# The rotary stage of a one-core kernel: scores on four 32-row tiles, rotation on GpSimd, a new order of work

**Profiler page.** The page is one execution under the profiler, slowest core; times in us unless marked ns, Lnnn a source line. Parts: engine busy times, 40 slices in busy tenths (PEclk is TensorE's granted clock), DMA queues, the critical chain, the costliest instruction groups (busy, mean ns, idle before and its releaser), DMA issues. The chain is left out here.

```text
span 4594.4 us, 154154 instructions
## 1 busy us (share of the span) xinstructions
PE 3932.2 (86%) x54127; PEld 2711.4 (59%) x54127; DVE 3217.9 (70%) x10489; ACT 2439.8 (53%) x7206; POOL 1554.8 (34%) x2220
## 2 busy tenths in 40 slices
PE   5669999999999658888888888888888866988897
PEld 5646666666666535666666666666666654433344
DVE  5845555555555657898888888888888965665556
ACT  2335555555555435665655565655655631555552
POOL 1326666666666410222222222222222223111112
PEclk9989999999999989998989899989988985999996
DMA  3000000000000021212122211212121211000001
GB/s 96 0 0 1 1 0 0 0 0 0 0 0 1 18 59 31 43 41 42 30 41 43 41 30 41 43 41 41 30 43 41 43 34 38 1 0 0 0 0 37
DMA packets 344604, 109.32 MB, mean 24 GB/s; under 512 B 288040, under 2 KB 332608, under 8 KB 344000
## 3 DMA queue, kind: packets, MB, share of 16 engines
q1 hardware_dynamic: 336160, 97.35, 10.0%
q10 hardware_dynamic: 7840, 3.85, 0.4%
HBM read 53.96 MB, written 47.19 MB: 22 GB/s over the span
## 5 line engine op out<-in xcount | busy, mean ns | idle before, releaser
L632 POOL TENSOR_SCALAR soft_probs<-soft_probs,soft_inv 128x128 f32<-128x128 f32 (+1 forms) x1024 | 763.0, 763 | 414.8 <-DVE soft_inv L669 414.8
L1275 ACT COPY delta_featT<-delta_ps_f 128x512 f32<-128x512 f32 x1024 | 575.4, 616 | 574.9 <-PE delta_ps_f L1390 573.1
L1390 PE MATMUL delta_ps_f<-const_ident,delta_feat_k 128*128 128x128 f32 x2048 | 442.0, 299 | 239.3 <-issue 225.5
L728 ACT ACTIVATE soft_probs<-soft_ps_s,soft_neg_max 128x128 f32<-128x128 f32 (+1 forms) x1024 | 416.3, 421 | 304.8 <-DVE soft_neg_max L683 304.3
L1114 DVE SCALAR_TENSOR_TENSOR delta_feat_q<-delta_y_q 128x256 f32<-128x256 f32 x1024 | 473.6, 463 | 21.8 <-ACT delta_y_k L1301 21.8
L1121 DVE TENSOR_TENSOR delta_feat_k<-delta_y_k 128x256 f32<-128x256 f32 x1024 | 438.4, 428 | 0.0
L1213 DVE TENSOR_TENSOR delta_products<-delta_solved,delta_coeff 128x31 f32<-128x31 f32 (+15 forms) x992 | 354.1, 357 | 110.0 <-ACT delta_y_k L1301 57.0
L1390 PE MATMUL delta_ps_f<-const_ident,delta_feat_q 128*128 128x128 f32 x2048 | 412.1, 285 | 15.3 <-issue 15.3
L1390 PEld LDWEIGHTS delta_ps_f<-const_ident,delta_feat_k 128*128 128x128 f32 x2048 | 234.6, 146 | 313.3 <-issue 245.7
L1375 PE MATMUL delta_ps_j<-w_delta_qkvb,delta_hT 128*128 128x512 f32 x768 | 398.2, 628 | 1.0 <-ACT delta_hT L1292 0.5
L1211 DVE TENSOR_TENSOR delta_solved<-delta_solved,delta_products 128x31 f32<-128x31 f32 (+15 forms) x992 | 393.2, 396 | 3.5 <-PE delta_ps_f L1390 0.2
(11 more groups left out here) (266 smaller groups left out, 8642.6 us busy)
## 6 DMA issues: line engine op xcount, KB each, us to landing
scratch_gram<-delta_gram SPq DMA_DIRECT2D x256, 68.0 KB, 4.3
delta_lanes<-scratch_gram SPq DMA_DIRECT2D x32, 544.0 KB, 4.3
scratch_solved<-delta_solved SPq DMA_DIRECT2D x32, 512.0 KB, 5.1
delta_inverse<-scratch_solved SPq DMA_DIRECT2D x256, 64.0 KB, 2.2
scratch_before<-residual SPq DMA_DIRECT2D x32, 128.0 KB, 1.8
residual<-scratch_before SPq DMA_DIRECT2D x8, 512.0 KB, 10.4
scratch_after<-residual SPq DMA_DIRECT2D x256, 16.0 KB, 1.4
residual<-scratch_after SPq DMA_DIRECT2D x32, 128.0 KB, 2.1
```

The lines of the kernel that those rows point to most:

```text
L632: pool.tensor_scalar(probs[w][:, i, cols], probs[w][:, i, cols], inv[w][:, i, j:j + 1], None, ALU.mult).then_inc(probs_ready, 1)
L728: mm = act.activation(probs[w][:, i, cols], halves(ps_s[g % 2])[:, i, cols], ACT.Exp, bias=neg_max[w][:, i, j:j + 1], accum_out=sums[w][:, ...
L1275: act.copy(featT[i][:, :, :].rearrange("p n (c s) -> p c n s", c=2)[:, :, :, 0:L], ps_f[i][:, :].rearrange("p (c n s) -> p c n s", c=2, s= ...
L1390: mm = pe.transpose(ps_f[i][:, at:at + P], feat[n][:, unit % RING, half, :], const["ident"][:, :])
```

**Starting point.**

| what | us |
|---|---|
| time, median of 3 runs (4599.49 to 4600.72) | 4600.12 |
| time of the profiled execution | 4596.19 |
| span of the profiled execution | 4594.4 |
| stretch 4060 to 4300 of the rotary stage, 240 us: PE busy | 214.91 |
| same stretch: DVE busy | 142.43 |
| same stretch: ACT busy | 125.75 |
| same stretch: POOL busy | 40.01 |
| same stretch: granted TensorE clock, share of full | 1.00 |

**Task.**

```python
q = jax.nn.silu(x @ Wq)
k = jax.nn.silu(x @ Wk)
v = x @ Wv
q, k, v = (split(q), split(k), split(v))      # 16 heads of 8 columns
q = _rope(q)                                  # t * cos + rot(t) * sin
k = _rope(k)
energy = jnp.einsum('bhnd,bhmd->bhnm', q, k)
energy = energy * jnp.tril(jnp.ones((n, n)))  # no softmax
out = jnp.einsum('bhnm,bhmd->bhnd', energy, v)
out = out.transpose(0, 2, 1, 3).reshape(b, n, EMBED)
gate = jax.nn.sigmoid(x @ Wg1 @ Wg2)
out = out * gate
out = (out - mu) / jnp.sqrt(var + EPS) * ln_w + ln_b
return out @ Wo
```

**Change tried.** Heads 4g to 4g+3 lie in rows 32g to 32g+31 of the turned queries and keys. The new code makes four masked copies of the queries instead of 16 (copy r keeps the r-th head of every group of four, by the new table `own_of_four`), straight from PSUM. A score matmul then takes the 32 rows of one group and the 128 columns of one tile, at tile position (32g, 0), and group g writes bank g; the four groups follow one another in the innermost loop. There are 16 such matmuls a tile, with one signal at their end. The units now run with g fastest: all of tile 0, then all of tile 1. `ps_s` grows from two banks to four; `ps_t` and `ps_o` shrink from two banks to one. The products with the sine and the sum of the rotation move from VectorE to GpSimd. The turning of the queries and keys, the masked copies and the turning of the normalized input move to the end of the step before, and the turning back of tile 0 into the step of its own attention. `xn` has one buffer, `qkT` two. The diff, without the semaphore names, blank lines and the longer removed bodies (they are in the code above):

```diff
-        qkT = sb("qkT", [P, 2, S])
-        q_head = [sb(f"q_head{g}", [P, PER, S]) for g in range(G)]
+        qkT = [sb(f"qkT{u}", [P, 2, S]) for u in range(2)]
+        q_own = [sb(f"q_own{u}", [P, PER, S]) for u in range(2)]
         kv = sb("kv", [P, H, PAD])
-        sm = [sb(f"sm{u}", [P, PER, P]) for u in range(2)]
+        sm = [sb(f"sm{g}", [P, PER, P]) for g in range(G)]
         oT = sb("oT", [P, TB, G, P])
         y, yn, yT = sb("y", [P, TB, D]), sb("yn", [P, TB, D]), sb("yT", [P, S])
-        ps_m, ps_p = bank("ps_m"), bank("ps_p")
-        ps_t = [bank(f"ps_t{u}") for u in range(TB)]
-        ps_s = [bank(f"ps_s{u}") for u in range(2)]
-        ps_o = [bank(f"ps_o{j}") for j in range(TB)]
+        ps_m, ps_p, ps_t, ps_o = bank("ps_m"), bank("ps_p"), bank("ps_t"), bank("ps_o")
+        ps_s = [bank(f"ps_s{g}") for g in range(G)]
...
-            def step(s, u, live):
+            def rope(item, w, j):
+                half = R // 2
+                pool.wait_ge(silu_ready, count(item, TB, j + 1))
+                pool.tensor_tensor(heads(by_cos[:, j, :]), heads(silu[:, j, :]), angles("rope_cos", j, 0, R), ALU.mult).then_inc(cos_ready, 1)
+                for first, other in ((0, half), (half, 0)):
+                    pool.tensor_tensor(heads(by_sin[:, j, :])[:, :, first:first + half], heads(silu[:, j, :])[:, :, other:other + half],
+                                       angles("rope_sin", j, first, first + half), ALU.mult).then_inc(sin_ready, 1)
+                pool.wait_ge(cos_ready, count(item, TB, j + 1))
+                pool.wait_ge(sin_ready, count(item, 2 * TB, 2 * (j + 1)))
+                if begun(item - 2):
+                    pool.wait_ge(kv_done, count(item - 2))
+                pool.nop(nofuse=True)
+                pool.tensor_tensor(qk[w][:, j, :, :].rearrange("p c d -> p (c d)"), by_cos[:, j, :], by_sin[:, j, :], ALU.add).then_inc(qk_ready, 1)
+            def step(s, u, live):
+                if live(1):
+                    rope(s - 1, 1 - u, 0)
+                if live(3):
+                    ln_rstd(pool, mv2, spread2[:, :], rstd2[:, :], const["neg_half"][:, 0:TB], ln2_done, rstd2_done, s - 3)
                 if live(0):
                     ln_rstd(pool, mv, spread[:, :], rstd[:, :], const["neg_half"][:, 0:TB], ln_done, rstd_done, s)
...
+                if live(1):
+                    rope(s - 1, 1 - u, 1)
             pipelined(pool, B, LAG, step)
         @block.vector
         def _(dve):
             dve.wait_ge(blank, 2)
-            def queries_and_keys(item, w, j):
+            def queries_and_keys(item, j):
                 dve.wait_ge(sig_ready, count(item, TB, j + 1))
                 if begun(item - 1):
-                    dve.wait_ge(cos_ready, count(item - 1, TB))
-                if begun(item - 1):
-                    dve.wait_ge(sin_ready, count(item - 1, 2 * TB))
+                    dve.wait_ge(qk_ready, count(item - 1, TB))
                 dve.tensor_tensor(silu[:, j, :], sig[:, j, :], ps_p[:, 0:2 * D], ALU.mult).then_inc(silu_ready, 1)
...
             def gated(item, w, j):
                 dve.wait_ge(back_turned, count(item, TB, j + 1))
                 if begun(item - 1):
                     dve.wait_ge(yn_ready, count(item - 1, TB))
-                dve.tensor_tensor(heads(y[:, j, :]), ps_t[j][:, :].rearrange("p (h c) -> p h c", c=PAD)[:, :, 0:R],
+                dve.tensor_tensor(heads(y[:, j, :]), ps_t[:, :].rearrange("p (h c) -> p h c", c=PAD)[:, :, 0:R],
                                   heads(gate[w][:, j, :]), ALU.mult).then_inc(y_ready, 1)
...
+            def mask(item, j, g):
+                n = G * j + g
+                if g == 0:
+                    dve.wait_ge(s_done, count(item, TB, j + 1))
+                if n >= G or begun(item - 1):
+                    dve.wait_ge(pv_done, UNITS * item + (n - G + 1))
+                dve.tensor_tensor(sm[g][:, :, :], ps_s[g][:, :].rearrange("p (h t) -> p h t", h=PER),
                                   const["causal"][:, :].unsqueeze(1).broadcast_to([P, PER, P]), ALU.mult).then_inc(sm_ready, 1)
-            def step(s, u, live):
+            def state(item):
+                dve.wait_ge(kv_done, count(item))
+                if begun(item - 1):
+                    dve.wait_ge(pv_done, count(item - 1, UNITS))
+                dve.tensor_tensor(kv[:, :, :], ps_m[:, :].rearrange("p (h c) -> p h c", c=PAD),
+                                  const["own_head"][:, :].unsqueeze(2).broadcast_to([P, H, PAD]), ALU.mult).then_inc(kv_ready, 1)
+            def step(s, u, live):
+                if live(2):
+                    mask(s - 2, 0, 0)
+                    state(s - 2)
+                    mask(s - 2, 0, 1)
                 if live(3):
-                    gated(s - 3, 1 - u, 0)
                     gated(s - 3, 1 - u, 1)
-                if live(0):
-                    ln_stats(dve, tiles(residual, s), stats, mv, ln_done, s)
+                if live(2):
+                    mask(s - 2, 0, 2)
+                if live(1):
+                    queries_and_keys(s - 1, 0)
+                if live(2):
+                    mask(s - 2, 0, 3)
                 if live(3):
                     dve.wait_ge(y_ready, count(s - 3, TB))
                     ln_stats(dve, y, stats2, mv2, ln2_done, s - 3)
...
+                if live(0):
+                    ln_stats(dve, tiles(residual, s), stats, mv, ln_done, s)
+                if live(1):
+                    queries_and_keys(s - 1, 1)
+                if live(3):
+                    dve.wait_ge(rstd2_done, count(s - 3, 2))
+                    if begun(s - 4):
+                        dve.wait_ge(yt_turned, count(s - 4))
+                    ln_apply(dve, yn, y, mv2, rstd2, yn_ready)
+                if live(2):
+                    mask(s - 2, 1, 0)
+                    mask(s - 2, 1, 1)
+                    gated(s - 2, u, 0)
+                    mask(s - 2, 1, 2)
+                    mask(s - 2, 1, 3)
+                if live(0):
+                    dve.wait_ge(rstd_done, count(s, 2))
+                    if begun(s - 1):
+                        dve.wait_ge(xt_turned, count(s - 1))
+                    ln_apply(dve, xn, tiles(residual, s), mv, rstd, xn_ready)
+                if live(3):
+                    x = tiles(residual, s - 3)
+                    dve.wait_ge(o_done, count(s - 3))
+                    dve.tensor_tensor(x, x, ps_m[:, 0:S].rearrange("p (j d) -> p j d", j=TB), ALU.add).then_inc(added, 1)
             pipelined(dve, B, LAG, step)
         @block.scalar
         def _(act):
             act.wait_ge(blank, 2)
-            def split_heads(item, g):
-                if begun(item - 1):
-                    act.wait_ge(s_done, count(item - 1, UNITS, TB * (g + 1)))
+            def split_heads(item, w):
+                act.wait_ge(qk_turned, count(item))
+                if begun(item - 2):
+                    act.wait_ge(pv_done, count(item - 2, UNITS))
+                src = ps_t[:, :].rearrange("p (c t) -> p c t", c=2)
+                act.copy(qkT[w][:, :, :], src)
                 for r in range(PER):
-                    h = PER * g + r
-                    mm = act.activation(q_head[g][:, r, :], qkT[:, 0, :], ACT.Copy, scale=const["own_head"][:, h:h + 1])
-                mm.then_inc(head_ready, 1)
+                    mm = act.activation(q_own[w][:, r, :], src[:, 0, :], ACT.Copy, scale=const["own_of_four"][:, r:r + 1])
+                mm.then_inc(qkt_ready, 1)
             def projected(item, w, j):
...
                 act.copy(v_pad[w][:, j, :, 0:R], heads(ps_p[:, 2 * D:3 * D]))
                 act.activation(sig[:, j, :], ps_p[:, 0:2 * D], ACT.Sigmoid).then_inc(sig_ready, 1)
...
+            def outputs(item, j):
+                act.wait_ge(pv_done, count(item, UNITS, G * (j + 1)))
+                if begun(item - 1):
+                    act.wait_ge(back_turned, count(item - 1, TB, j + 1))
+                act.copy(oT[:, j, :, :], ps_o[:, :].rearrange("p (g t) -> p g t", g=G)).then_inc(ot_ready, 1)
+            def step(s, u, live):
                 if live(1):
                     projected(s - 1, 1 - u, 0)
                 if live(2):
-                    split_heads(s - 2, 1)
-                    split_heads(s - 2, 2)
+                    outputs(s - 2, 0)
+                if live(1):
+                    projected(s - 1, 1 - u, 1)
                 if live(3):
                     act.wait_ge(yt_turned, count(s - 3))
                     if begun(s - 4):
...
                     act.activation(yT[:, :], ps_m[:, 0:S], ACT.Identity, bias=weight["rot_ln_b"][:, 0:1],
                                    scale=weight["rot_ln_w"][:, 0:1]).then_inc(yt_ready, 1)
                 if live(2):
...
+                    outputs(s - 2, 1)
+                if live(1):
+                    split_heads(s - 1, 1 - u)
+                if live(0):
+                    act.wait_ge(xt_turned, count(s))
+                    if begun(s - 1):
```

(184 more changed lines are left out.)

17 lines of the change are left out of this document (2 added, 15 removed).

**After the run.** New time over old: 0.9844, so faster.

The changed kernel takes 4525.44 us (median of 4 runs, 4524.33 to 4536.40) against 4599.81 us for the kernel before beside it. The ratio is 0.9844 with a 95% interval of 0.9827 to 0.9861, so 74 us or 1.6% faster.

A forecast was written before the change was run, and what follows sets the result against it. The prediction took no engine as full and a loop of waits as the bound: five legs, named as 16 to 17.5 us, taken as 16.8. Saving 2.4 us on some 32 items, 77 us, gave 4523 us, range 4470 to 4580.

The forecast's parts named there:

- a loop of waits: Rotary stage: no engine is full and waits set the period, 16 to 17.5 us an item, taken as 16.8.
- scores of tile 0, until VectorE starts: First leg of an item's loop: the scores of tile 0 on TensorE, put at 1.2 to 1.9 us.
- masks of tile 0, state, gating, silu product: Second leg of an item's loop: masks, state and gating on VectorE, put at 4.2 us.
- last values of tile 0, second projection, sigmoid, silu product: Third leg of an item's loop: last values, second projection, sigmoid and product, put at 3.2 us.
- normalization, masks of tile 1, second gating: Fourth leg of an item's loop: normalization and four masks of tile 1 with the second gating, put at 3.8 us.
- last values of tile 1, copies at the end of the step: Fifth leg of an item's loop: last values, output copy, query copy and four masked copies, put at 3.5 us.
- way to the other side: TensorE idle about 3 us each step, clock lower, its work over 20 us an item: about 4640 us; slower 0.15.
- The work of the engines: Per item: TensorE falls to 11 to 13 us, ScalarE by about 5, VectorE keeps about 9.6, GpSimd rises to about 7.
- The rotation: Sine products and sum leave VectorE for GpSimd, taking near 1.8 us an item off VectorE.
- The saving: Rotary stage: 2.4 us saved on each of some 32 items, 77 us in all, so 4523 us.

**Why the prediction was right, and where its steps were off.**

**The outcome.** The kernel became faster, 4599.8 to 4525.4 us, since the 16 small products of a tile run on four row tiles side by side and TensorE is no longer the full engine (busy 214.9 of 240 us before, 183.4 after). With the scores put back at full height, a signal for each group, and all else of the change kept, the kernel took 4633.9 us; it leaves out the separation of the groups, so only its time is read. So the row tiles are worth 108 us there, and without them the new order, the four masked copies and the rotation on GpSimd cost 35 us against the kernel before (4598.4 beside it). What the new order adds once the row tiles are there was not measured. Sixteen score products took 1.17 us at full clock where four products of full height took 3.60, 3.1 times as long. The Trainium skill gives 3.07 times for four row tiles with 512 columns (TensorE: Matmul & The Clock Gate, section "Measured speedup vs the span model"); the trace agrees, here with 128 columns a product.

**The period of the loop.** The prediction held that no engine would be full and that a loop of waits would set the period, and this is what the timeline shows. It took 16.8 us an item; measured are 17.07 in the mean, as items of 16.85 and about 17.3 take turns. That the sum came so near is in part luck, as its legs show beside the shorter items (us):

| leg | put at | measured, idle time filled, full clock | measured, changed kernel |
|---|---|---|---|
| scores of tile 0, until VectorE starts | 1.2 to 1.9 | 1.34 | 2.25 |
| masks of tile 0, state, gating, silu product | 4.2 | 4.08 | 4.65 |
| last values of tile 0, second projection, sigmoid, silu product | 3.2 | 2.75 | 2.75 |
| normalization, masks of tile 1, second gating | 3.8 | 3.28 | 3.27 |
| last values of tile 1, copies at the end of the step | 3.5 | 3.92 | 3.93 |
| sum | 15.9 to 16.6 | 15.37 | 16.85 |

The terms of the prediction add up to 15.9 to 16.6 us, not to the 16 to 17.5 that it named, and the 16.8 that it took lies above what they give. It was 1.4 us above what the loop takes at full clock, and this stood in for the 1.5 us of the lower clock, which the sum had left out.

**The step that failed: the clock.** The prediction put a fall of the granted clock, in some 3 us of idle time at the end of each step, only into its way to the other side, and priced it at 4640 us, with the whole of TensorE's work at the lower level. The fall does happen, in a kernel that nevertheless became faster, and in every item from the fifth on. In the item read, behind 2.1 us of idle time the granted clock is 0.58 of full speed, so mostly the lower level (1.2 GHz), for 3.9 us in which TensorE is busy throughout, and after them it is 1.00 again. In the loop it lengthens two pieces, the scores of tile 0 (2.09 for 1.17 us) and the state product (1.70 for 1.12). With the idle time filled by two useless products the kernel took 4474.7 us against 4525.4, so the fall costs about 50 us, some 40% of what the change could have brought. The Trainium skill says that a gate sets TensorE's clock by how busy the engine has lately been (TensorE: Matmul & The Clock Gate, section "What's actually happening"); the filled kernel agrees, since it ran the same products at 1.00 throughout.

**The work of the engines.** For an item of 17.07 us, TensorE was put at 11 to 13 us: 183.4 us in 240 are 13.0, part of it at the lower clock. VectorE was put at 9.6 and measured 9.6. GpSimd was put at about 7 and measured 6.1; a sine product costs 400 ns there where VectorE took 283, and a sum 726 ns. ScalarE was to lose about 5 us and lost 4.7. The scores were put at 1.0 to 1.9 us a tile: they took 1.17, and 2.09 below full clock.

**The rotation.** The 1.8 us that it takes from VectorE were counted as work moved, not as time gained, and that holds: put back on VectorE, the kernel took 4523.8 us, no more than with it on GpSimd.

**The saving.** The item before was put at 19.2 us; it took 19.45 in the mean of ten. So both periods were put about 0.25 us too low, and their difference, 2.4 us an item, was hit: 2.38. On 32 items that is 76 us, and the stage became 76.4 us shorter. The time fell by 74.

**To carry to other kernels.**

When a packing of small products takes an engine off its limit, add up the loop of waits that is left, leg by leg from the rows; then look for the longest piece of idle time that the new order makes on TensorE, and price the legs behind it at the lower clock too. A group whose records have two durations for the same shape is where to look. Check that the period you take follows from its legs, and measure it over several items, since items can take turns. Work moved off an engine that has idle time in the loop brought nothing here: the rotation took the kernel to the same time on either engine.

**What the runs showed of the hardware.**

- Behind 2.1 us of idle time in an item of about 17 us TensorE's clock was lowered in every item from the fifth on. With the rotation put back on VectorE the idle time came as 0.26 and 1.67 us, and the clock fell in about three items of four. With two useless products in it 0.40 us were left, and it fell in none. The kernel before, whose matmuls waited at most 0.79 us for another engine, stayed at 1.00 in the stretch 4060 to 4300.
- The idle time alone does not settle it. In the second item the scores right after 2.02 us of idle time still took 1.17 us, and only the state product behind them took 1.79; in the fourth, the 3.9 us behind 2.11 us of idle time ran at 1.00. With the scores at full height and one signal a tile, 12 of 32 items had scores of tile 0 at 3.67 us behind the same 2.0 to 2.1 us, the others at about 5.3. What decides between them no run here shows.
- 16 f32 products on four row tiles have 32 records that start about 29 ns apart ((1.17 - 0.27) us / 31, with 270 ns for one), and their 32 weight loads take 0.98 us in the same stretch and add nothing to it.
- GpSimd's three products of the rotation beside VectorE's masks did not slow these: 681 ns with them, 688 before.
